# Decoding 4-bit weights in pairs, interleaving x1 with the first feed-forward group, and adapters in fp32r

## What was changed

- Attention units are decoded two at a time: the steps have 1024 columns for each partition instead of 512, with a second set of buffers for the odd pairs, and the first two feed-forward units are the ninth pair. The k and v units are added on VectorE, so that 8 instead of 12 units are multiplied on TensorE; the adapters of q, k and v enter through two thin products (`pe_t`, `pe_mt_adapters`).
- Only the first four token tiles are normalised and turned in the first stage. The other twelve follow in a new stage, in which each chunk of x1 is followed by the first feed-forward group on that chunk.
- From the second group on, adapter products are fp32r: gate and up take two matmuls each, down takes one, with split parts stacked along the partitions; ScalarE and GpSimd make the split parts. A group's units are now ordered gate, up, gate, up, down, down.
- Adapters come already padded from the host, so the clearing of their buffers falls away, and each is one transfer.

```diff
--- before.py
+++ after.py
+GU = 2 * CH
+PAIRS = ATT // 2 + 1
+QKV = 3 * R
+KINDS = [(0, 0), (0, 1), (1, 0), (1, 1), (0, 2), (1, 2)]
...
+    def sp_pair(sp, p):
+        if p >= 2:
+            sp.wait_ge(pieced, PIECES * (p - 1))
+        src = codes[2 * p:2 * p + 2].rearrange("u p n -> p u n")
+        sp.dma_start((codes_sb, codes_odd)[p % 2][:], src).then_inc(pair_in[p % 2], 16)
...
+    def act_lft_hi(act, f):
+        b = f % 2
+        act.wait_ge(lft_in[b], 16 * (f // 2 + 1))
+        if f == 2:
+            act.wait_ge(lora_lo, 4)
+        else:
+            act.wait_ge(lft_lo, f - 2)
+        nc.scalar.copy(lft_low[LOW], lft[LOW, b]).then_inc(lft_hi, 1)
+
+    def pool_lft_lo(pool, f):
+        b = f % 2
+        pool.wait_ge(lft_hi, f - 1)
+        nc.gpsimd.tensor_tensor(lft_r[:, b], lft[:, b], lft_low[:].bitcast(F32),
+                                ALU.subtract).then_inc(lft_lo, 1)
...
+    def act_pair(act, p):
+
+        C = (codes_sb, codes_odd)[p % 2][:]
+        a, b, c, d = pieces_of(p)
+        n = MIX * (p - 2)
+        act.wait_ge(pair_in[p % 2], 16 * (p // 2) + 16)
+        if p >= 2:
+            act.wait_ge(mixed, n + 1)
+        act_prelu(b, C, PIECE_B)
+        if p >= 2:
+            act.wait_ge(mixed, n + 2)
+        act_prelu(a, C, PIECE_A)
+        if p >= 2:
+            act.wait_ge(mixed, n + 3)
+        act_prelu(c, C, PIECE_C)
+        act_clamp(act, p, c)
+        if p >= 2:
+            act.wait_ge(mixed, n + 4)
+        act_prelu(d, C, PIECE_D)
...
+    def dve_value(dve, r, a, b, c, d):
+
+        dve.wait_ge(pieced, PIECES * r + 2)
+        nc.vector.scalar_tensor_tensor(out=a, in0=a, scalar=KA, in1=b, op0=ALU.add,
+                                       op1=ALU.min).then_inc(mixed, 1)
+        dve.wait_ge(pieced, PIECES * r + 4)
+        dve.wait_ge(mixed, MIX * r + 1)
+        nc.vector.scalar_tensor_tensor(out=c, in0=c, scalar=-SHIFT, in1=a, op0=ALU.add,
+                                       op1=ALU.min).then_inc(mixed, 1)
+        dve.wait_ge(pieced, PIECES * r + 5)
+        dve.wait_ge(mixed, MIX * r + 2)
+        nc.vector.scalar_tensor_tensor(out=d, in0=d, scalar=KD, in1=c, op0=ALU.add,
+                                       op1=ALU.max).then_inc(mixed, 1)
...
+    def dve_kv(dve, p):
+        dve.wait_ge(mixed, MIX * p + MIX)
+        nc.vector.tensor_tensor(pair_of(p)[:], pair_of(p)[:], pair_of(p - 1)[:],
+                                ALU.add).then_inc(kv_summed, 1)
...
+        elif w < 2:
+            if w == 0:
+                pe.wait_ge(lora_lo, 4)
+                pe.wait_ge(lft_lo, f - 1)
+            cols = lft_r[:, i, w * CH:(w + 1) * CH]
+            nc.tensor.matmul(bank, lh_r[:, w], cols, start=True, stop=False)
+            mm = nc.tensor.matmul(bank, lh_lo[:, w], cols, start=False, stop=True)
+        else:
+            mm = nc.tensor.matmul(bank, dn_r[:, f * P:(f + 1) * P], ldown_r[:], start=True, stop=True)
+        mm.then_inc(lora_ready, 1)
...
+    def pe_t(pe):
+        pe.wait_ge(att_folded, 2)
+        for o in range(KT):
+            mm = nc.tensor.matmul(ps[0:QKV, 6], lb3[:, o], w3[:, o], start=(o == 0), stop=(o == KT - 1))
+        mm.then_inc(t_ready, 1)
+
+    def act_t(act):
+        act.wait_ge(t_ready, 1)
+        nc.scalar.copy(t3[0:QKV], ps[0:QKV, 6]).then_inc(t_copied, 1)
+
+    def pe_mt_adapters(pe):
+        pe.wait_ge(t_copied, 1)
+        for kt in range(KT):
+            nc.tensor.matmul(ps[:, kt], la3[0:QKV, kt * P:(kt + 1) * P], t3[0:QKV],
+                             start=False, stop=False)
...
-        if k == 0 and g > 0:
+        if k == 0 and g == 1:
+            act.wait_ge(x1_ready, KT * NCH)
             act.wait_ge(x1_turned, KT * NCH)
-            if real(4 * NCH * (g - 1)):
-                act.wait_ge(down, 4 * NCH * (g - 1))
...
-    def pe_mt(pe, u):
-
-        o, j = divmod(u - KT, 3)
-        pe.wait_ge(att_folded, KT + o + 1)
-        pe.wait_ge(mixed, MIX * u + MIX)
-        for kt in range(KT):
-            mm = nc.tensor.matmul(ps[:, kt, :], wt[:, u % 2, kt * P:(kt + 1) * P], w3[:, o],
-                                  start=(u == KT), stop=False)
-        mm.then_inc(summed_in, 1)
+    def pe_mt(pe, p):
+
+        first, last = p == 2, p == PAIRS - 2
+        if p in (4, 7):
+            pe.wait_ge(kv_summed, p // 3)
+        else:
+            pe.wait_ge(mixed, MIX * p + MIX)
+        if first:
+            pe.wait_ge(att_folded, 2)
+        for h in range(2):
+            for kt in range(KT):
+                mm = nc.tensor.matmul(ps[:, kt, :], pair_of(p)[:, h, kt * P:(kt + 1) * P],
+                                      w3[:, 2 * ((p - 2) // 3) + h],
+                                      start=(first and h == 0), stop=(last and h == 1))
+                if last and h == 1:
+                    mm.then_inc(mt_ready, 1)
+        if not last:
+            mm.then_inc(summed_in, 1)
...
-        pe.wait_ge(mt_lo_done, KT)
-        pe.wait_ge(xlo_done, SUB * (c + 1))
-        if real(n - KT + 1):
-            pe.wait_ge(x1_hi, n - KT + 1)
-            pe.wait_ge(x1_lo, n - KT + 1)
+        if f == 0:
+            pe.wait_ge(xlo_done, SUB * (c + 1))
+        if c > 0:
+            pe.wait_ge((silu_done, hmul_done)[f % 2], 2 * (c - 1) + f // 2 + 1)
         for kt in range(KT):
+            if n == 0:
+                pe.wait_ge(mt_lo_done, kt + 1)
...
-        if S == 0:
-            pe.wait_ge(x1_lo, KT * NCH)
+            pe.wait_ge(lo_done, PER * g + (2 * i + w + 1))
+        k = KINDS.index((i, w))
         for kt in range(KT):
+            if g == 0 and (i, w) == (0, 0):
+                pe.wait_ge(x1_lo, KT * c + kt + 1)
...
+            pe_t(pe)
+            pe_mt(pe, 2)
+            pe_mt_eye(pe)
+            pe_mt_adapters(pe)
+            x_turn(pe, 0)
+            x_turn(pe, 1)
+            pe_mt(pe, 4)
+            pe_mt(pe, 5)
+            x_turn(pe, 2)
+            x_turn(pe, 3)
+            pe_mt(pe, 7)
+            pe_lora(pe, ATT)
+            pe_lora(pe, ATT + 1)
...
+            for c in range(NCH):
+                nxt = SUB * (c + 1)
+                pe_x1(pe, KT * c)
+                if c == 1:
+                    pe_lora(pe, ATT + 4)
+                pe_x1(pe, KT * c + 1)
+                pe_x1_turn(pe, KT * c)
+                if c == 0:
+                    pe_lora(pe, ATT + 2)
+                elif c == 1:
+                    pe_lora(pe, ATT + 5)
+                pe_x1(pe, KT * c + 2)
+                pe_x1_turn(pe, KT * c + 1)
+                if c == 3:
+                    pe_lora(pe, ATT + PER)
+                pe_x1(pe, KT * c + 3)
+                pe_x1_turn(pe, KT * c + 2)
+                if c == 0:
+                    x_turn(pe, nxt)
+                    x_turn(pe, nxt + 1)
+                else:
+                    pe_down(pe, 0, 0, c - 1, 0)
+                if c > 0:
+                    pe_x1_turn(pe, KT * c + 3)
+                pe_gate_up(pe, 0, 0, c, 0, 0)
+                if c > 0:
+                    pe_down(pe, 0, 0, c - 1, 1)
+                else:
+                    pe_x1_turn(pe, KT * c + 3)
+                if c == 0:
+                    pe_lora(pe, ATT + 3)
+                elif c == 3:
+                    pe_lora(pe, ATT + PER + 1)
+                if 0 < c < NCH - 1:
+                    x_turn(pe, nxt)
+                    x_turn(pe, nxt + 1)
+                pe_gate_up(pe, 0, 0, c, 0, 1)
+                if c < NCH - 1:
+                    x_turn(pe, nxt + 2)
+                    x_turn(pe, nxt + 3)
+                pe_gate_up(pe, 0, 0, c, 1, 0)
+                if c > 0:
+                    pe_down(pe, 0, 0, c - 1, 2)
+                if c == 3:
+                    pe_lora(pe, ATT + PER + 2)
+                pe_gate_up(pe, 0, 0, c, 1, 1)
+                if c > 0:
+                    pe_down(pe, 0, 0, c - 1, 3)
+                if c == 3:
+                    pe_lora(pe, ATT + PER + 3)
```

More of the change, by code:

```diff
@@ new lines, in lft_load, with act_lora_hi @@
+        if f >= 2:
+            sp.wait_ge(lora_ready, PER * (f // 2 - 1) + 2 * b + 2)
+        sp.dma_start(lft[:, b], row_of(lora_ft, f)).then_inc(lft_in[b], 16)
+    LOW = slice(QB, P)
+    HALF_FF = FF // 2
+    def act_lora_hi(act):
+        act.wait_ge(lora_ready, PER)
+        act.wait_ge(started, 2)
+        nc.scalar.copy(lh_r[:], lh[:]).then_inc(lora_hi, 1)
+        nc.scalar.copy(ldown_r[:], ldown[:]).then_inc(lora_hi, 1)
+        for k in range(2):
+            if k == 1:
+                act.wait_ge(lora_lo, 3)
+            nc.scalar.copy(lft_low[LOW, 0:HALF_FF],
+                           dn[LOW, k * HALF_FF:(k + 1) * HALF_FF]).then_inc(lora_hi, 1)
@@ new lines, in act_pieces @@
+    def act_pieces(act, u):
+        b, r = u % 2, rank(u)
+        n = MIX * max(r - 2, PAIRS - 1)
+        act.wait_ge(codes_in[b], 16 * (alone(u) // 2) + 16)
+        act.wait_ge(mixed, n + 1)
+        act_prelu(piece_b[:, b], codes_sb[:, b], PIECE_B)
+        act.wait_ge(mixed, n + 2)
```

(231 more changed lines are left out.)

649 lines of the change are left out of this document (339 added, 310 removed).

## The computation

```python
def _dequant(codes, scales):
    w = NF4[codes]                       # 16 fixed values
    ...
def _lin_lora(x, W, A, B):
    base = jnp.einsum('bsh,oh->bso', x, W)
    lora = jnp.einsum('bsr,or->bso', jnp.einsum('bsh,rh->bsr', x, A), B)
    return base + lora
...
q, k, v = (_lin_lora(x, W[j], A[j], B[j]) for j in range(3))   # x is the layer-normed input
attn = (q + k + v) / 3.0
o = _lin_lora(attn, W[3], A[3], B[3])
x1 = x + o
g, u = _lin_lora(x1, Wg, Ag, Bg), _lin_lora(x1, Wu, Au, Bu)
h = jax.nn.silu(g) * u
d = _lin_lora(h, Wd, Ad, Bd)
return x1 + d
```

## Baseline

| | |
|---|---|
| time, median of 3 runs | 934.58 us (934.45 to 938.98) |
| the profiled execution | 935.97 us, its span 934.2 us |
| TensorE (PE) matmuls busy | 827.9 us, 89% of the span |
| TensorE weight loads (PEld) | 574.4 us, 61% |
| VectorE (DVE) | 567.6 us, 61% |
| ScalarE (ACT) | 393.4 us, 42% |
| GpSimd (POOL) | 205.2 us, 22% |
| HBM traffic | 38.16 MB read, 4.19 MB written, 45 GB/s |

### Its profile

One profiled execution on the slowest core, in us unless ns is written; L12 is line 12 of the kernel. 1 busy time (PEld: TensorE's weight loads), 2 busy tenths in 40 slices (PEclk: granted clock), 3 DMA queues, 4 the chain that ended last, 5 costly groups with the idle time before them and its releaser, 6 DMA issues. The chain is left out here.

```text
span 934.2 us, 10840 instructions
## 1 busy us (share of the span) xinstructions
PE 827.9 (89%) x3548; PEld 574.4 (61%) x3548; DVE 567.6 (61%) x1327; ACT 393.4 (42%) x675; POOL 205.2 (22%) x187
## 2 busy tenths in 40 slices
PE   2577769899999999999999999999968888888875
PEld 0233357677777777777777777787744434444432
DVE  3777556665456456456456456423467788787783
ACT  3666545544344344444443443211214444544431
POOL 2000001122222222222222222222113323223221
PEclk9799989999999999999999999999979999999997
DMA  5422111211111111111112111010000101101100
GB/s 157 127 71 78 45 51 31 69 49 50 45 49 49 46 47 50 46 39 58 46 38 61 46 38 45 1 66 1 11 1 12 45 24 46 46 24 46 39 19 34
DMA packets 26551, 43.06 MB, mean 46 GB/s; under 512 B 4368, under 2 KB 6576, under 8 KB 26496
## 3 DMA queue, kind: packets, MB, share of 16 engines
q1 hardware_dynamic: 26496, 42.37, 14.7%
HBM read 38.16 MB, written 4.19 MB: 45 GB/s over the span
## 5 line engine op out<-in xcount | busy, mean ns | idle before, releaser
L478 PE MATMUL ps<-x_hi,w_hi 128*128 128x512 f32 x448 | 189.9, 424 | 2.4 <-DVE x_lo L526 2.4
L480 PE MATMUL ps<-x_hi,w_lo 128*128 128x512 f32 x448 | 175.4, 392 | 0.0
L479 PE MATMUL ps<-x_lo,w_hi 128*128 128x512 f32 x448 | 175.1, 391 | 0.0
L602 DVE TENSOR_TENSOR acc<-acc,ps 128x512 f32<-128x512 f32 x112 | 75.7, 685 | 78.8 <-PE ps L480 78.8
L365 POOL TENSOR_TENSOR w_lo<-wt,w_hi 128x512 fp32r<-128x512 f32 x42 | 54.7, 1303 | 274.7 <-ACT w_hi L360 274.7
L593 POOL TENSOR_TENSOR h_lo<-hf,h_hi 128x512 fp32r<-128x512 f32 x56 | 72.1, 1287 | 177.7 <-ACT h_hi L588 177.4
L478 PEld LDWEIGHTS ps<-x_hi,w_hi 128*128 128x128 f32 x448 | 84.3, 188 | 30.2 <-issue 13.9
L581 DVE TENSOR_TENSOR hf<-hf,ps 128x512 f32<-128x512 f32 x56 | 38.4, 687 | 101.1 <-PE ps L480 101.1
L479 PEld LDWEIGHTS ps<-x_lo,w_hi 128*128 128x128 f32 x448 | 84.4, 188 | 25.2 <-issue 8.7
L480 PEld LDWEIGHTS ps<-x_hi,w_lo 128*128 128x128 f32 x448 | 84.4, 188 | 18.0
L575 ACT ACTIVATE hf<-ps 128x512 f32<-128x512 f32 x56 | 33.5, 597 | 143.7 <-PE ps L480 143.7
(11 more groups left out here) (120 smaller groups left out, 1378.4 us busy)
## 6 DMA issues: line engine op xcount, KB each, us to landing
codes_sb<-in_codes SPq DMA_DIRECT2D x58, 256.0 KB, 2.6
scale_sb<-in_scale_rows SPq DMA_DIRECT2D x92, 128.0 KB, 2.9
acc<-in_x SPq DMA_DIRECT2D x4, 1024.0 KB, 5.8
ctx<-in_ctx SPq DMA_DIRECT2D x16, 256.0 KB, 2.6
out<-fin SPq DMA_DIRECT2D x16, 256.0 KB, 2.0
lft<-in_lora_ft SPq DMA_DIRECT2D x56, 16.0 KB, 1.9
spec<-in_spectral SPq DMA_DIRECT2D x1, 448.0 KB, 3.3
rt<-in_router SPq DMA_DIRECT2D x1, 272.0 KB, 3.6
```

The costliest lines, as they stand in the source:

```text
L478: nc.tensor.matmul(bank, hi, rhs_hi, start=start, stop=False)
L479: nc.tensor.matmul(bank, hi, rhs_lo, start=False, stop=False)
L480: return nc.tensor.matmul(bank, lo, rhs_hi, start=False, stop=stop)
L602: nc.vector.tensor_tensor(tile, tile, ps[:, 4 + s % 2], ALU.add).then_inc(added, 1)
```

## A guess before measuring

It took a chain of small decode steps with all sixteen tiles to pace the first stage, and TensorE the x1 stage and feed-forward groups; 934.6 - 38 (through group 0) - 15 (adapters) = 882 us, range 864 to 906 us.

## Timing with the edit

The edit saved 7.1% of the run time.

The changed kernel takes 868.39 us (median of 4 runs, 867.83 to 870.29) against 934.52 us for the kernel before in the same comparison: a ratio of 0.9288, 95% interval 0.9268 to 0.9307. The predicted 882 us lay 13.6 us too high; the range, 864 to 906 us, held the time. The profiled execution has a span of 866.0 us, 68.2 us less than the 934.2 us of before (the medians differ by 66.1 us).

A forecast was written before the change was run, and what follows sets the result against it.

The forecast's parts named there:

- The first stage: Decoding of attention units before x1: fewer tiles and wider steps let x1 start near 78 us instead of 126.5.
- VectorE's work: Before x1: nine decoded pairs cost about 45 us; folds, sums, tile subtractions and statistics bring VectorE to 58 us.
- 8 us of waits: Before x1: time added to VectorE's 58 us of work in reckoning when x1 starts.
- 12 us until the first codes are decoded: At the kernel's start: some 12 us pass before decoding has its first codes, counted into x1's start near 78 us.
- The interleaved stage: x1 with feed-forward group 0: grows from 134.5 to 145 us, so group 0 ends near 223 us instead of 261.
- 48 deferred transposes: x1 with group 0: the twelve tiles moved there add about 8 us of TensorE, by 10.6 us for 64.
- The adapters: Groups 1 to 5: ten fp32r matmuls at 0.23 us replace six products at 1.07, saving about 3 us each, 15 in all.
- The extra splits on ScalarE and GpSimd: Feed-forward groups: the added splitting fits into idle time, with 28 and 18 of 68 us busy.
- The way to slower: x1 with group 0: TensorE waits some 14 us per chunk, stage 200 us, kernel 940 us; chance of slower 0.04.

## Looking back

### Why the prediction was right

It was right in direction, in mechanism and within its range, and 13.6 us too careful. The main cause of the gain is the first stage, in which the attention units are decoded: the first matmul of x1 starts at 71.6 instead of 123.4 us, 51.9 of the 68.2 us by which the span fell. It got shorter mainly because twelve of the sixteen token tiles left it: with all sixteen put back, x1 started 39.6 us later.

- **The first stage.** The prediction said that no engine was full there, that a chain of decode steps with all sixteen tiles hung on it set the pace, and that x1 would start near 78 us. VectorE's work was sized rightly: 58 us forecast, 57.1 measured, against 77.9 before. To this it added 8 us of waits, which was right (8.2 measured), and 12 us until the first codes are decoded, which was too much: VectorE's first step starts at 6.24 us. It also took the end of this stage before the change for 126.5 us, 3.1 us late, so its gain is 48.5 us there against 51.9 measured. Of the 51.9 us, 20.8 are VectorE's smaller work (77.9 - 57.1) and 31.1 are time in which VectorE did not work (123.4 - 77.9 = 45.5 us before, 71.5 - 57.1 = 14.4 us after).
- **What made it short.** The prediction gave no price to the single parts. With all sixteen tiles put back into the first stage, x1 started 39.6 us later and the kernel took 903.3 us (18.7 us of the 39.6 are VectorE's added work, the rest time in which it did not work, while ScalarE stood 29.8 us for TensorE's transposes); with k and v no longer summed, 11.2 us later and 878.4 us; with the steps cut back to 512 columns, 2.4 us later and 871.0 us, a time that the scatter of the runs does not tell from 868.4. The three add up to 53.2 us, near the 51.9; that is luck in part, since the waits in the first of these runs depend on where it placed the tile steps. No run undid the single transfer of each adapter, with which TensorE's first product starts at 10.7 instead of 15.5 us; what that is worth is open. So the deferred tiles are the main cause, the four units that TensorE no longer multiplies the second, and the width of the steps a small one. A step of 1024 columns takes 1.22 us against two of 0.69, but the two halves of a cut step overlap and take 1.29 us together, so that 36 more instructions on VectorE added only 2.8 us to its busy time. The Trainium skill, page "VectorE: DVE Perf Modes", section "The TRN2 errata — SBUF-src ops pay a fixed extra latency per instruction", says that each such instruction pays a fixed cost whatever its length, and gives (N+151)/0.96 ns for an fp32 add of two tensors. The trace agrees for a single step (1225 ns at 1024 columns, 688 at 512), yet the price in a stream of steps was about half of the 157 ns that the formula's 151/0.96 gives as an estimate for each: 2.8 us for 36, or 77 ns.
- **The interleaved stage** (x1 together with feed-forward group 0). The prediction let it grow from 134.5 to 145 us, 8 us of it for 48 deferred transposes and a few for stalls. From the first matmul of x1 to the first gate product of group 1 it took 129.8 us (71.56 to 201.35), against 131.0 before (123.44 to 254.41). So this term was forecast as 10.5 us more and measured as 1.2 us less. The transposes are in it, 6.8 us of TensorE, but three gains outweigh them, of which the prediction had set the first off against stalls and did not count the other two here. TensorE was idle for 4.3 us, against 5.7 before. Its granted clock was 1.00 throughout, against 0.97 before, when x1 began right behind a wait of 6.74 us and part of the stretch went by at 1.2 GHz: about 4 us, an estimate from 0.03 of 131.0 us. And the stretch held ten full-precision adapter products before, and four with eight fp32r matmuls after, about 2 us less by estimate (0.86, 1.25 and 0.23 us each). No run took the three apart. This term is the mis-sized one: up to the first gate product of group 1 the forecast gain was 38 us and the measured one 53.1 (254.41 - 201.35), 11.7 us of the difference from here and 3.4 from the first stage.
- **Why deferring was nearly free.** The interleaving made it so. With the tiles deferred but x1 run first and group 0 behind it, the kernel took 904.8 us, 36.4 us more: TensorE waited for split tiles while x1 ran alone, and VectorE was busy for only 35.7 of 85 us in group 0. So either half of the move alone gave up some 35 us, in both cases with waits that depend in part on the order chosen for that run. Both halves together would account for the 66.1 us in all, less 15.8 for the adapters, 10.0 for the k and v sum and 2.6 for the width, about 38 us by estimate; a kernel with both undone was not run.
- **The adapters.** 3 us per group and 15 us in all were forecast; the period of a group fell from 70.68 to 67.75 us, and with full-precision adapters on 128 rows the kernel took 884.2 us, 15.8 us more, at a period of 70.68 us. The forecast's own figures do not give its 3 us: six products at 1.07 us less ten at 0.23 are 4.1. It came out right because the 1.07 was too high: 1.07 is the busy time of a product, while it took up 0.86 us of the stream (by TensorE's timeline, 1.09 us together with one fp32r matmul of 0.23), and 6 x 0.86 - 2.3 is 2.9. So the agreement here is luck in part. The extra splits on ScalarE and GpSimd were free, as forecast: TensorE was busy for 67.70 of the 67.70 us of a later group.
- **The way to slower** (TensorE waiting some 14 us per chunk in the interleaved stage) did not come, as the 4.3 us of idle time show.

### What to carry to other kernels

Where three engines each work about three fifths of a stage and none is full, look for a ring of waits between in-order queues; taking work out of the ring can pay more than its own busy time (here 31 us of waits besides 21 us of work), while wider steps paid little here. The work must go where other engines have slack beside a full TensorE, so move it together with an interleaving that gives it such a place: here, with either half of the move undone, about 35 us were lost. And when a part is undone for a test, undo its shape as well: an adapter product on 64 rows was not the old product on 128.

### What the runs showed of the hardware

- A full-precision product that contracts 64 or 32 rows among products of 128 rows costs more than one of 128 rows padded with zeros: six products per group took the period from 70.68 to 73.00 us, 0.39 us for each. The Trainium skill, page "TensorEngine Tiling (Array Packing)", section "Key Properties", says that changing the tiling mode drains TensorE. The runs agree in so far as the product on fewer rows costs more; that a drain is what it pays for, no run here shows.
- TensorE's granted clock was 0.83 on average over the 111 us of the first stage with all tiles in it, where it was busy for 65.3 us, and 0.98 over the 71.5 us without the twelve, where it was busy for 51.3: the stage in which it waited more had the lower clock. In the run with x1 first, the matmuls behind a wait of 2.45 us followed each other at 0.43 us, and later ones at 0.23 us; these are the two levels, 1.2 and 2.4 GHz. The granted clock of the two windows, before and from the first of these matmuls on:

```profile
155.00:160.00 5.00, 2.49 (x15) 1.71 (x13) 3.13 (x6) 3.55 (x6) 0.00 (x0) 1.00 0.00 0
160.00:165.00 5.00, 4.82 (x15) 3.87 (x16) 0.62 (x2) 0.58 (x2) 0.00 (x0) 0.66 0.02 3
```

- A 512-column decode step of VectorE takes 688 ns in the first stage, where GpSimd is busy for 2.5 of 73.9 us (steps of 512 columns there), and 1312 ns on average in group 1 of the changed kernel (205 to 273 us), where GpSimd is busy for 29.4 of 68.0 us. The groups of VectorE, in that order, and the last decode step in the second stretch:

```profile
L412 DVE SCALAR_TENSOR_TENSOR piece_d<-piece_d,piece_c 128x512 f32<-128x512 f32 x10 | 6.5, 688 | 0.5
```

```profile
L399 DVE SCALAR_TENSOR_TENSOR piece_d<-piece_d,piece_c 128x512 f32<-128x512 f32 x8 | 10.5, 1312 | 0.8
L440 DVE SCALAR_TENSOR_TENSOR wt<-piece_d,scale_sb 128x512 f32<-128x512 f32 x9 | 6.2, 693 | 1.2
```

The last decode step, of the same shape, kept its 693 ns there, so GpSimd's being busy is not the whole of it. It cost nothing that shows, since TensorE was busy for 68.52 of 68.60 us of that group; no run isolated its cause.
